# Context transposes in a PSUM bank of their own, and a fourth expert product in two parts

### What is the reference?

```python
x = x + cross_attention(layernorm(x), ctx)    # 16 heads of 16, 257 context tokens of 192 features, scores clipped at 1e4
x = x + self_attention(layernorm(x))          # 16 heads, causal with a distance decay, 32 tokens
x = x + ffn(layernorm(x))                     # shared SwiGLU expert, and 8 routed experts:
# ffn
probs = softmax(fx @ w_gate + gate_bias)
top_val, top_idx = top_k(probs, 2)            # two of eight experts get a weight, the others zero
hid = swiglu(fx @ w1_shared)
for e in range(8):
    routed += wdense[:, e:e + 1] * (hid @ w2[e])
```

### What was edited?

The context transposes go into bank 7, in two parts that follow each other through that bank: four full 128 x 128 transposes of the low channels (512 columns), and, once those are copied and subtracted, two of the high channels (256 columns). Each part has its own copy on ScalarE and subtraction on VectorE, and the place of all of these in the engines' orders moves; with them move ScalarE's second copy of the transposed probabilities, VectorE's second low key and the end of a group. The two products of `finish` go to banks 0 and 1; ScalarE copies one of them out into a new tile, and the next keys wait until both are read. In the last stage the fourth expert product (unit 3) is cut into its two 128-row chunks, the second behind the heads' projection; on VectorE the routing (probabilities, maximum, index) moves behind the heads, the residual ahead of the accumulation, and the accumulation's second half behind the normalisation.

```diff
...
 parts = [sc(f"part{k}", [P, DC * G, T]) for k in range(2)]
+recip_rows = sc("recip_rows", [P, DC * P])
 xwo_raw = OT[:, NT - DC:NT].rearrange("p t c n -> p t (c n)")
...
-psK, psP, psS, psO, psM = (pb[:, 0, :], pb[:, 1, :]), (pb[:, 2, :], pb[:, 3, :]), (pb[:, 4, :], pb[:, 5, :]), pb[:, 6, :], pb[:, 7, :]
-psT = pb[:, 0:2, 0:3 * P]
+psK, psP, psS, psO, psM = (pb[:, 0, :], pb[:, 1, :]), (pb[:, 2, :], pb[:, 3, :]), (pb[:, 4, :], pb[:, 5, :]), pb[:, 6, :], (pb[:, 0, 0:DC * P], pb[:, 1, 0:DC * P])
+psT = pb[:, 7, :]
 w2_v = w2.rearrange("e (c p) n -> (e c) p n", p=P)
 LOW, HIGH = slice(0, 2 * KT * P), 2 * KT * P
+CHANNELS = ((LOW, psT), (slice(HIGH, HIGH + KT * P), psT[:, 0:KT * P]))
 def reach(eng, s, value):
...
             if before(p, NP - 2):
-                sp.wait_ge(t_done, p + 1)
+                sp.wait_ge(t_done, p * 2 + 2)
                 load_context(sp, p + 2, j)
...
     @block.scalar
     def _(act):
-        def context_hi(n, k):
-            act.wait_ge(t_done, n + 1)
-            nc.scalar.activation(TR[k][:, 0, :].rearrange("p (a n) -> p a n", a=2), psT, ACT.Copy).then_inc(t_hi, 1)
+        def context_hi(n, k, part):
+            cols, ps = CHANNELS[part]
+            act.wait_ge(t_done, n * 2 + part + 1)
+            nc.scalar.activation(TR[k][:, 0, cols], ps, ACT.Copy).then_inc(t_hi, 1)
+        def reciprocal_rows(i):
+            act.wait_ge(rt_done, i + 1)
+            reach(act, m_free, i)
+            nc.scalar.activation(recip_rows[:], psM[1], ACT.Copy).then_inc(m_copied, 1)
         def keys_hi(n, k):
...
                 nc.scalar.activation(PTs[k][:, kt, :], psP[kt], ACT.Copy).then_inc(pt_act, 1)
-        context_hi(0, 0)
+        context_hi(0, 0, 0)
+        context_hi(0, 0, 1)
+        context_hi(1, 1, 0)
         keys_hi(0, 0)
-        context_hi(1, 1)
+        context_hi(1, 1, 1)
         def step(i, j, p):
...
                 keys_hi(p + 1, 1 - j)
-            exponentials(a, 0, p, j, (0,))
             if after(p, 0):
                 weights(a - 1, 1, (0,))
-            exponentials(a, 0, p, j, (1,))
+            exponentials(a, 0, p, j, (0,))
             if before(p, NP - 2):
-                context_hi(p + 2, j)
-            exponentials(a, 0, p, j, (2, 3))
+                context_hi(p + 2, j, 0)
+            exponentials(a, 0, p, j, (1, 2, 3))
+            if before(p, NP - 2):
+                context_hi(p + 2, j, 1)
             exponentials(a + 1, 1, p, j, (0, 1))
+            if j == 0 and after(i, 0):
+                reciprocal_rows(i - 1)
         over_pairs(act, step)
...
         weights(B - 1, 1, (0,))
+        reciprocal_rows(NG - 1)
     @block.vector
     def _(dve):
-        def context_lo(n, k):
-            dve.wait_ge(t_hi, n + 1)
-            nc.vector.tensor_tensor(TR[k][:, 1, :].rearrange("p (a n) -> p a n", a=2), psT,
-                                    TR[k][:, 0, :].bitcast(f32).rearrange("p (a n) -> p a n", a=2), ALU.subtract).then_inc(t_lo, 1)
+        def context_lo(n, k, part):
+            cols, ps = CHANNELS[part]
+            dve.wait_ge(t_hi, n * 2 + part + 1)
+            nc.vector.tensor_tensor(TR[k][:, 1, cols], ps, TR[k][:, 0, cols].bitcast(f32), ALU.subtract).then_inc(t_lo, 1)
         def keys_lo(n, k, c):
...
             nc.vector.tensor_tensor(parts[0][:].rearrange("p (c b) q -> p c b q", c=DC),
-                                    psM[:, 0:DC * P].rearrange("p (c b q) -> p c b q", c=DC, b=G), vl, ALU.mult).then_inc(fin_step, 1)
+                                    psM[0].rearrange("p (c b q) -> p c b q", c=DC, b=G), vl, ALU.mult).then_inc(fin_step, 1)
             dve.wait_ge(fin_step, i * 3 + 1)
...
             dve.wait_ge(fin_step, i * 3 + 3)
+            dve.wait_ge(m_copied, i + 1)
             nc.vector.tensor_tensor(OT[:, bass.ds(i, 1), :, :].rearrange("p a c t -> p (a c t)"),
-                                    parts[0][:].rearrange("p cb q -> p (cb q)"), psM[:, DC * P:2 * DC * P],
+                                    parts[0][:].rearrange("p cb q -> p (cb q)"), recip_rows[:],
                                     ALU.mult).then_inc(m_free, 1)
-        context_lo(0, 0)
+        context_lo(0, 0, 0)
+        context_lo(0, 0, 1)
+        context_lo(1, 1, 0)
         for c in range(DC):
             keys_lo(0, 0, c)
-        context_lo(1, 1)
+        context_lo(1, 1, 1)
         def step(i, j, p):
...
                 keys_lo(p + 1, 1 - j, 0)
-                keys_lo(p + 1, 1 - j, 1)
             if after(p, 0):
...
             clip(a + 1, 1, 0)
+            if before(p, NP - 2):
+                context_lo(p + 2, j, 0)
+            if before(p, NP - 1):
+                keys_lo(p + 1, 1 - j, 1)
             if j == 1 and after(i, 0):
                 finish_scale(i - 1)
+            clip(a + 1, 1, 1)
             if before(p, NP - 2):
-                context_lo(p + 2, j)
-            clip(a + 1, 1, 1)
+                context_lo(p + 2, j, 1)
             if j == 0 and after(i, 0):
...
     @block.tensor
     def _(pe):
-        def transpose_context(n, k, loads, phase):
-
-            if phase == 0:
-                pe.wait_ge(ctx_in[k], loads)
-                reach(pe, k_lo, n * 2)
-            else:
-                pe.wait_ge(t_crossed, n + 1)
-            apart(pe)
-            tiles = [CXl[k][:, x, t, :] for x in range(2) for t in range(KT)]
-            tiles += [CXh[k][:, t].rearrange("p x c -> p (x c)") for t in range(KT)]
-            for m in range(3):
-                for h in range(2):
-                    bank = h ^ phase
-                    o = psT[:, bank, m * P + 64 * h:m * P + 64 * h + 64]
-                    last = nc.tensor.transpose(o, tiles[3 * bank + m][ROWS[h]], ident[ROWS[h], ROWS[h]])
-            last.then_inc(t_done if phase else t_crossed, 1)
+        def transpose_low(n, k, loads):
+            pe.wait_ge(ctx_in[k], loads)
+            reach(pe, t_lo, n * 2)
+            for x in range(2):
+                for t in range(KT):
+                    o = (x * KT + t) * P
+                    last = nc.tensor.transpose(psT[:, o:o + P], CXl[k][:, x, t, :], ident[:])
+            last.then_inc(t_done, 1)
+        def transpose_high(n, k):
+            pe.wait_ge(t_lo, n * 2 + 1)
+            for t in range(KT):
+                last = nc.tensor.transpose(psT[:, t * P:t * P + P], CXh[k][:, t].rearrange("p x c -> p (x c)"), ident[:])
+            last.then_inc(t_done, 1)
         PASSES = ((0, 0), (0, 1), (1, 0))
...
             if phase == 0:
-                pe.wait_ge(t_lo, n + 1)
+                pe.wait_ge(t_lo, n * 2 + 2)
             else:
...
             if phase == 0:
-                pe.wait_ge(t_lo, n + 1)
+                pe.wait_ge(t_lo, n * 2 + 2)
                 reach(pe, pt_act, (n - 1) * 2)
...
             last.then_inc(pv_done, 1)
-        def finish(i):
+        def finish(i, keys_out):
             pe.wait_ge(rst_ready, i + 1)
             pe.wait_ge(pst_ready, i + 1)
-            reach(pe, m_free, i)
+            pe.wait_ge(k_lo, keys_out)
             for m, rst in enumerate((PST, RST)):
                 for par in range(2):
-                    o = psM[ROWS[par], m * DC * P:(m + 1) * DC * P].rearrange("p (c n) -> p c n", c=DC)
+                    o = psM[m][ROWS[par], :].rearrange("p (c n) -> p c n", c=DC)
                     rhs = rst[:].rearrange("p (c e b) q -> p e c (b q)", c=DC, e=2)[:, par]
...
         pe.wait_ge(pads, 1)
-        transpose_context(0, 0, LOADS, 0)
-        transpose_context(0, 0, LOADS, 1)
+        transpose_low(0, 0, LOADS)
+        transpose_high(0, 0)
         keys(0, 0, 0)
         keys(0, 0, 1)
+        transpose_low(1, 1, LOADS)
         values(0, 0, 0)
         values(0, 0, 1)
-        transpose_context(1, 1, LOADS, 0)
-        transpose_context(1, 1, LOADS, 1)
+        transpose_high(1, 1)
         def step(i, j, p):
...
             scores(a, 0, p, j, 0)
+            if j == 1 and after(i, 0):
+                pe.wait_ge(fin_step, i * 3 - 2)
+                pe.wait_ge(m_copied, i)
             if more:
...
             if before(p, NP - 2):
-                transpose_context(p + 2, j, i * LOADS + 2 * LOADS, 0)
+                transpose_low(p + 2, j, i * LOADS + 2 * LOADS)
             if after(p, 0):
...
                 weigh(1, 1 - j, 1 if j else 3)
-            if before(p, NP - 2):
-                transpose_context(p + 2, j, i * LOADS + 2 * LOADS, 1)
+            if isinstance(p, int) and p == 0:
+                pe.wait_ge(v_evac, 1)
             if more:
...
             if j == 0 and after(i, 0):
-                finish(i - 1)
+                finish(i - 1, p * 2 + 4)
+            if before(p, NP - 2):
+                transpose_high(p + 2, j)
             if more:
...
         weigh(1, 1, 3)
-        finish(NG - 1)
+        finish(NG - 1, NP * 2)
         AWh, AWl = sb("AWh", [P, 4, DC, D], f32r), sb("AWl", [P, 4, DC, D], f32r)
...
                 hidden(s, 0)
-                wait(dve, "grec_ready", s + 1)
```

(44 more changed lines are left out.)

### Where does the old version spend its time?

One profiled execution on the slowest core, in us unless ns is written; L12 is line 12 of the kernel. 1 busy time (PEld: TensorE's weight loads), 2 busy tenths in 40 slices (PEclk: granted clock), 3 DMA queues, 4 the chain that ended last, 5 costly groups with the idle time before them and its releaser, 6 DMA issues. The chain is left out here.

```text
span 711.6 us, 25918 instructions
## 1 busy us (share of the span) xinstructions
PE 629.5 (88%) x9226; PEld 524.6 (74%) x9226; DVE 495.6 (70%) x1500; ACT 414.4 (58%) x1106; POOL 290.0 (41%) x536
## 2 busy tenths in 40 slices
PE   2968999999999999999997689978999999999986
PEld 2857787787787887877876569867777777777774
DVE  5736667667666666666676377556888888888863
ACT  3528677777777776777776265633444544454422
POOL 5113554433544534544434423122445344544433
PEclk9989999999999999999999599997999999999999
DMA  7071221111121111211100000000000000000000
GB/s 209 1 193 25 54 53 44 37 40 34 52 52 34 47 29 44 52 51 30 46 6 10 17 0 1 1 1 1 9 9 15 7 7 7 15 7 7 7 16 16
DMA packets 46421, 22.93 MB, mean 32 GB/s; under 512 B 20850, under 2 KB 45876, under 8 KB 46388
## 3 DMA queue, kind: packets, MB, share of 16 engines
q1 hardware_dynamic: 46324, 22.49, 11.7%
q0 software_dynamic: 64, 0.00, 0.1%
HBM read 20.39 MB, written 2.10 MB: 32 GB/s over the span
## 5 line engine op out<-in xcount | busy, mean ns | idle before, releaser
L564 ACT ACTIVATE PR<-SC,neg_max 128x257 f32<-128x257 f32 x256 | 127.9, 504 | 0.3 <-DVE SC L617 0.3
L617 DVE TENSOR_SCALAR_CACHE_REDUCE SC<-pb 128x257 f32<-128x257 f32 x256 | 97.8, 420 | 30.7 <-PE pb L777 30.7
L486 POOL COPY PL<-PR 128x4 f32<-128x4 f32 x64 | 12.4, 193 | 181.4 <-ACT PR L564 181.4
L777 PE MATMUL pb<-KR,QB 64*128 64x258 f32 x768 | 75.2, 299 | 0.4
L623 DVE COPY PTs<-pb 128x512 f32<-128x512 f32 x64 | 43.9, 686 | 36.4 <-PE pb L791 36.4
L791 PE MATMUL pb<-ident,PR 64*128 64x64 f32 x1024 | 58.1, 231 | 4.2 <-ACT PTs L571 1.0
L603 DVE TENSOR_TENSOR TR<-pb,TR 128x768 fp32r<-128x768 f32 x32 | 30.7, 958 | 40.1 <-ACT TR L540 40.1
L777 PEld LDWEIGHTS pb<-KR,QB 64*128 64x128 f32 x768 | 55.6, 188 | 4.0 <-DVE SC L617 3.1
L791 PEld LDWEIGHTS pb<-ident,PR 64*128 64x128 f32 x1024 | 46.0, 140 | 14.8 <-issue 9.9
L608 DVE SCALAR_TENSOR_TENSOR KR<-pb,bk,KR 128x512 fp32r<-128x512 f32 x64 | 45.1, 747 | 16.8 <-ACT KR L546 16.8
L898 PE MATMUL pb<-W2h,HTh 128*128 128x512 f32 x128 | 55.1, 430 | 0.3 <-ACT weighted L1469 0.2
(11 more groups left out here) (251 smaller groups left out, 1860.8 us busy)
## 6 DMA issues: line engine op xcount, KB each, us to landing
CXl<-in_ctx_dram SPq DMA_DIRECT2D x64, 128.0 KB, 2.5
CXh<-in_ctx_dram SPq DMA_DIRECT2D x64, 64.0 KB, 2.5
X<-in_x_dram SPq DMA_DIRECT2D x4, 512.0 KB, 8.1
OT<-in_L_ffn_w_dram SPq DMA_DIRECT2D x16, 128.0 KB, 2.1
out_dram<-X SPq DMA_DIRECT2D x16, 128.0 KB, 1.7
QT<-n_L_ffn_w_shared_in_dram SPq DMA_DIRECT2D x1, 512.0 KB
QT<-in_L_ffn_w_shared_dram SPq DMA_DIRECT2D x1, 512.0 KB
wqraw<-in_L_xattn_Wq_dram SPq DMA_DIRECT2D x1, 256.0 KB, 3.7
```

Source lines behind the costliest of these rows:

```text
L564: nc.scalar.activation(PR[k][:, g, :], SC[k][:, g, :], ACT.Exp, bias=neg_max[k][:, g:g + 1], scale=-1.0, accum_out=sums[par][:, g, k:k + 1 ...
L617: nc.vector.tensor_scalar(SC[k][:, g, :], psS[r][:, 0:S], -CLAMP, CLAMP, ALU.max, ALU.min, accum_out=neg_max[k][:, g:g + 1]).then_inc(clip ...
L777: last = nc.tensor.matmul(psS[h][:, 0:SP_], q, KR[k][ROWS[h], c, kb, x, :], start=m == 0, stop=m == 2)
```

### How long did it take before?

| What | Value |
|---|---|
| time, median of 3 runs | 713.11 us (712.9 to 715.02) |
| profiled execution, its time / its span | 713.34 us / 711.6 us |
| busy over the span: PE, DVE, ACT, POOL | 88%, 70%, 58%, 41% |
| pair loop, 70 to 385 us: PE, DVE, ACT, POOL busy | 292.16, 213.59, 234.79, 146.07 us |
| last stage, 500 to 690 us: PE, DVE, ACT, POOL busy | 177.52, 162.69, 86.09, 89.01 us |
| granted TensorE clock in both stretches | 1.00 of full speed |

### Faster or slower?

Faster: a run takes 1.5% less time than it did.

The changed kernel took 702.28 us (median of 4 runs, 700.17 to 704.20) against 713.00 us of the kernel before beside it: a ratio of 0.9847, with a 95% interval of 0.9817 to 0.9878, or 10.7 us. The profiled execution took 702.98 us, its span is 701.2 us.

The account below looks back on a forecast made before the run. TensorE was taken to set the pair loop's pace; 0.7 us a pair saved, less two allowances of 0.1 to 0.15, left about 14 us over 30 pairs, plus 0 to 2 us in the last stage: 699 us, 691 to 710.

Parts of the forecast that it names:

- the wait on which it was built: Pair loop: TensorE idles 14.1 us ahead of the context transposes, which wait for VectorE's second low key in shared banks.
- First step: Pair loop: waits ahead of context transposes and second product with the values, 0.5 and 0.2 us a pair, both go.
- Second step: Pair loop: full 128-wide context transposes cost a little more than the half ones, allowed 0.1 to 0.15 us a pair.
- Third step: Pair loop: new small waits, at the next keys and key banks held by the group's end, 0.1 to 0.15 us a pair.
- The last stage, 0 to 2 us: Last stage: earlier heads shorten the 0.9 us wait by about 0.4, against half an accumulation moved; 0 to 2 us gained.
- The way to slower: Pair loop: high part's subtraction ends 1 us a pair after TensorE wants the keys, about 719 us; slower 0.11.

### Why was the prediction right, and where its steps missed?

The forecast was 699 us, faster, and 702.28 us were measured. The direction was right, and the wait on which it was built did go. That the total came so close is luck: two terms of the sum were off in opposite directions. The pair loop was to give 14 us and gave 5.3 us when it alone was changed (708.67 us, ratio 0.9926, interval 0.9899 to 0.9954). The last stage was to give 0 to 2 us and gave 6.3 us alone on one chip (ratio 0.9912) and 3.3 us on another (0.9954).

**The main cause of the gain.** The 10.7 us come from both parts of the change, alone worth 5.3 and 6.3 us on one chip. In the pair loop, TensorE no longer waits for the second low key (the low remainder of the second half of the keys, made by VectorE) before it transposes the next context, since the transposes have a bank of their own: the stretch from the scores to the second product with the values fell from 1.712 to 1.145 us a pair, 16.4 us over 29 pairs. Most of it was given back in the same loop, so that two pairs went only from 21.64 to 21.37 us. In the last stage the projection of the heads comes 0.5 us earlier (4.64 us after the turned probabilities in place of 5.16), and a step takes 14.17 us, where the old order takes 14.26 us in some steps and 14.65 us in others.

**First step: both waits, 0.7 us a pair, go.** The larger one went. Of the smaller one, for VectorE's copy of the probabilities, part stayed. The copy did move ahead of the second low key, but it starts only when the first low key is made, and it ends at 236.90, 0.69 us after its start at 236.21. TensorE's weight loads for the product start 0.12 us behind that, after an idle time of 0.17 us, in every steady pair (the profile names ScalarE's copy, but that ends 0.1 us earlier):

```profile
237.03 0.51 PEld L821 LDWEIGHTS pb<-PTs,VR 128*32 128x32 f32 x32 [0.17 <-ACT PTs L580]
```

So 0.57 us a pair were saved, not 0.7.

**Second step: 0.1 to 0.15 us a pair for the full transposes.** Under-sized. In the place ahead of the values the high transposes take 0.367 us where the half-row ones took 0.207. The scores ahead of them, in 64-row halves, also take longer: 0.461 us ahead of them in place of 0.367 ahead of the values, in every second pair. Together that is 0.21 us a pair. The Trainium skill, in "TensorEngine Tiling (Array Packing)", section Key Properties, says that a change of tiling mode drains TensorE. This trace agrees, with the 0.09 us by which the same scores take longer when full-size transposes follow them; how much of that is the drain itself no run separates. Four transposes in a row among full-size products, from which the cost was read, do not show that.

**Third step: as much again for new waits.** Under-sized, and named on the wrong side. It looked at the keys, which wait for the group's end (two small products that close a group of two pairs); the first half of the keys grew by only 0.08 us. What waits is the group's end: it now writes to the key banks and so needs both keys to be read, and the same change had moved the second low key behind the context's low part. The stretch from the scores to the group's end went from 0.450 to 0.742 us. With the key put ahead of the context's low part in those pairs it is 0.453 us again, and the loop takes 323.9 us in place of 327.7: that wait alone cost about 4 us. In time the kernel took 698.92 us with it (ratio 0.9792, interval 0.9745 to 0.9839); the change itself has 0.9847 (0.9817 to 0.9878), and the intervals overlap, so the 4 us rest on the two profiles.

Steps one to three make 0.14 us a pair where 0.4 to 0.5 were forecast.

**The last stage, 0 to 2 us.** The mechanism was right for most steps of the first profile: the normalised rows come 0.47 us earlier, but the moved half accumulation (0.48 us) stands ahead of the row maximum, and a step takes 14.17 us in place of 14.26. One step of the kernel before, from the turned probabilities to the projection and the normalised rows (5.16 and 8.70 us after their start):

```profile
592.62 0.71 DVE L993 STREAM_TRANSPOSE probT<-prob 128x512 f32<-128x512 f32 x1 [0.95 <-POOL prob L986]
...
597.78 0.35 PE L898 MATMUL pb<-AWh,o2h 128*128 128x256 f32 x1
...
601.32 0.41 DVE L1068 TENSOR_SCALAR xn<-X,mv,rs 128x256 f32 x1
```

and one of the kernel after (4.64 and 8.23 us):

```profile
583.84 0.71 DVE L1018 STREAM_TRANSPOSE probT<-prob 128x512 f32<-128x512 f32 x1 [0.94 <-POOL prob L1011]
...
588.48 0.39 PE L923 MATMUL pb<-AWh,o2h 128*128 128x256 f32 x1
...
592.07 0.41 DVE L1093 TENSOR_SCALAR xn<-X,mv,rs 128x256 f32 x1
```

The step that failed is that the old order was taken to have one step time. It has two: in some steps VectorE's gate weights (the routing weights of the experts) last as long as a GpSimd sum that started 16 to 21 ns ahead of them, 0.74 us in place of 0.15, and the step takes 14.65 us in place of 14.26. That befell two steps of one profile of the kernel before and eleven of another; in the four profiles of the new order no step of 14.65 us is seen. Neither half of the change in this stage takes time off by itself: VectorE's routing moved alone gave ratios of 0.9994 and 1.0015, the expert product split alone 1.0012 and 1.0048. That the part was worth 6.3 us on one chip and 3.3 us on the other lies in the kernel before: at a mean granted clock of 0.975 or more it took 713.0 us on the one and 710.2 us on the other, while the part alone took 705.9 and 705.7 us. That the steps of 14.65 us make this difference was only argued. Thirteen steps of 0.09 us make but 1.2 us, so the 3.3 us are not fully accounted for either.

**The way to slower**, a high part of the context that is subtracted too late for the keys by 1 us a pair, did not happen. VectorE ended it 0.66 us (at 240.51) or, in every second pair, 1.03 us before the keys that read it started:

```profile
240.09 0.42 DVE L619 TENSOR_TENSOR TR<-pb,TR 128x256 fp32r<-128x256 f32 x1
...
241.17 0.64 PE L745 MATMUL pb<-TR,KVh 64*128 64x512 f32 x4
```

So the 0.08 us by which those keys grew are not this wait, and stay unexplained. The price put on this way was also mis-added: 1 us a pair over 30 pairs on top of the forecast makes about 729 us, not 719.

### What carries over to other kernels?

Moving tiles between banks can move the wait to whatever is put into the banks that are left: list, for every tile that changes banks, which reader must now be done first, and where the same change has put that reader. Here it was the group's end, moved into the key banks, and cost about 4 us. Price an instruction in its new neighbourhood: here the 64-row scores took 0.09 us longer where full-size transposes followed them. And where one engine must be early and another free early, half of such a change can measure as nothing, as both halves did here, so a test of one half says little about the whole.

### What did the runs show of the hardware that was not expected?

In some steps of the last stage VectorE's instruction of 8 columns with two inputs in SBUF (the gate weights) took 0.74 us in place of 0.15, when a GpSimd sum over SBUF had started 16 to 21 ns before it, and ended with that sum. When the sum had started 11 to 17 ns before it, VectorE came through, and GpSimd's sum took 0.77 us in place of 0.73. The probabilities' small product on VectorE is longer likewise: 0.60 us beside GpSimd's block of keys, 0.22 us behind it. The Trainium skill, in "SBUF — State Buffer", section Who interferes with whom, says that a VectorE instruction with two SBUF inputs contends with a GpSimd instruction that reads SBUF, and that the order of issue decides which one blocks. The traces agree that the two contend, with those 0.74 and 0.15 us. Which of them was the longer hung on a few nanoseconds, and by the recorded starts GpSimd was first either way.

TensorE's granted clock at the start of the last stage differed between executions of one kernel. Its mean was 0.89 and 0.73 in the first two steps of one profile of the kernel before (35.80 us), 0.96 and 0.83 in another (32.23 us). It fell after stretches in which TensorE had been waiting (busy for 1.7 of the 4.6 us ahead of the second step in the first of these), and for a time stood at 0.50, the lower of its two levels, 1.2 GHz. Two profiles of one kernel thus differ by 3.6 us in these two steps.
